# The second-layer attention of one half moved into the steps of the attention before it, with tiles of its own

### Which function is being tuned?

```python
x = x + tanh(g_xattn[0]) * L0_xattn(layernorm(x), ctx)     # 8 heads of 128
x = x + tanh(g_ffn[0])   * L0_ffn(layernorm(x))            # 32 experts, top 2
x = x + tanh(g_xattn[1]) * L1_xattn(layernorm(x), ctx, bias, mask)   # 16 heads of 8
x = x + tanh(g_ffn[1])   * L1_ffn(layernorm(x))            # low rank, gelu
x = x + tanh(g_xattn[2]) * L2_xattn(layernorm(x), ctx, phi)          # one head of 128
x = x + tanh(g_ffn[2])   * L2_ffn(layernorm(x))            # fp8 product, one scale per tensor
x = x + tanh(g_xattn[3]) * L3_xattn(layernorm(x), ctx, mask)         # 16 heads of 8
x = x + tanh(g_ffn[3])   * L3_ffn(layernorm(x))            # 16 experts + shared
# L2_xattn: att = (x Wq' + bq)(ctx Wk' + bk)' / sqrt(128) + c * phi ; softmax(att) (ctx Wv' + bv)
# L2_ffn:   scale = 448 / max(max|t|, 1e-12) over the whole tensor t; q = fp8(t * scale) / scale, for x and weight
# L3_xattn: softmax needs, per token and head, the maximum of 154 scores
```

### Which lines change?

The event list is re-ordered, and tiles and code follow it. The low-rank part, the attention of layer 2 and the norm of the fp8 part of half 0 (q 6, 8, 10) are all laid inside steps 30 to 42; q 7 and q 9 follow behind step 42. The scores of q 8 and 9 are added into `phi` itself and no longer into `scores_sb`; the transposed probabilities go to two tiles of their own (`main2`, `rem2`) and no longer to `pT`. The score maxima of q 12, before a loop outside the list, are events `max 0` to `max 15`, and the norm, turn, query and split of q 13 are placed between them. The maximum over partitions for the fp8 scale is taken by one product of a matrix of ones with a diagonal one, and a reduction of 128 columns on all partitions, and no longer by a transposition, a reduction and a second product.

```diff
 MIDDLE = """
     step 0, expert 8, step 1, expert 9, step 2, expert 10, step 3, expert 11, step 4, expert 12,
     step 5, expert 13, expert 14, step 6, expert 15, step 7, mix 3, step 8, back 3, step 9, add 3, stats 5, step 10,
-    norm 5, turn 5, step 11, project 5, step 12, split 5, step 13, row 5, step 14, step 15, step 16, step 17,
+    norm 5, turn 5, step 11, project 5, split 5, step 12, step 13, step 14, step 15, row 5, step 16, step 17,
     step 18, step 19, step 20, step 21, step 22, step 23, step 24, step 25,
-    step 26, stats 6, step 27, norm 6, turn 6, step 28, step 29, step 30, step 31,
-    head 6, gelu 6, step 32, step 33, step 34, q1 6, step 35, scale 8, step 36, tail 6, step 37, stats 8, step 38,
-    step 39, norm 8, step 40, turn 8, step 41, step 42,
-    stats 7, head 8, norm 7, turn 7, project 8, head 7, gelu 7, exps 8, q1 7, probs 8, tail 7,
-    stats 9, share 8, tail 8, norm 9, turn 9, stats 10, head 9, norm 10, top 10, turn 10, project 9, exps 9, bias 10,
+    step 26, stats 6, step 27, norm 6, turn 6, step 28, step 29, step 30, head 6, step 31, gelu 6, scale 8, step 32,
+    q1 6, step 33, step 34, tail 6, stats 8, step 35, norm 8, turn 8, step 36, head 8, row 8, exps 8, step 37,
+    probs 8, step 38, share 8, tail 8, stats 10, step 39, step 40, norm 10, turn 10, step 41, top 10, bias 10, step 42,
+    stats 7, norm 7, turn 7, head 7, gelu 7, q1 7, tail 7, stats 9, norm 9, turn 9, row 9, head 9, exps 9,
     probs 9, share 9, tail 9, stats 11, norm 11, turn 11, scale 10, tail 10, stats 12, norm 12, turn 12, scale 11, bias 11,
-    project 12, tail 11
+    project 12, split 12, tail 11, stats 13, max 0, row 12, norm 13, max 1, turn 13, max 2, max 3, project 13, max 4,
+    split 13, max 5, max 6, max 7, max 8, row 13, max 9, max 10, max 11, max 12, max 13, max 14, max 15
 """
...
+        am_diag = experts[:, 3456:3584]
...
+        main2, rem2 = experts[:, 3584:4096], parts[0:KR, 0:2, :].rearrange("p a c -> p (a c)").bitcast(F32)
...
             def spread_amax(q):
-                i = int(q == 8)
-                key = ("amax_t", q)
+                key = ("amax_b", q)
                 bank = begin_t(key)
                 pe.wait_ge(am_ready, 1 if q == 8 else 2)
-                end_t(nc.tensor.transpose(bank[0:1, 0:128], am[:, i:i + 1], ident), key)
-                key = ("amax_b", q)
-                bank = begin_t(key)
-                wait_t_read(pe, ("amax_t", q))
-                end_t(mm(bank[:, 0:1], ones[0:1, :], am2[0:1, i:i + 1], start=True, stop=True), key)
+                end_t(mm(bank[:, 0:128], ones[:, :], am_diag, start=True, stop=True), key)
...
                 i = int(q == 8)
-                key = ("amax_t", q)
-                wait_t_full(dve, key)
-                free_t(v.tensor_reduce(am2[0:1, i:i + 1], t_bank(key)[0:1, 0:128], AX.X, ALU.max), key)
-                wait_t_read(dve, key)
+                settle()
+                v.tensor_scalar(am_diag, ident, am[:, i:i + 1], None, ALU.mult).then_inc(am_ready, 1)
                 key = ("amax_b", q)
                 wait_t_full(dve, key)
-                free_t(v.tensor_scalar(fsc[:, 2 + i:3 + i], t_bank(key)[:, 0:1], 1e-12, None, ALU.max), key)
+                free_t(v.tensor_reduce(fsc[:, 2 + i:3 + i], t_bank(key)[:, 0:128], AX.X, ALU.max), key)
                 wait_t_read(dve, key)
+                link(v.tensor_scalar(fsc[:, 2 + i:3 + i], fsc[:, 2 + i:3 + i], 1e-12, None, ALU.max))
...
                     wait_s_full(dve, q, 0)
-                    wait_exp_done(dve, 5, 15)
-                    sc = scores_sb[:, q % 2, :, :]
-                    v.tensor_tensor(sc, slot(q, 0)[:, :, 0:SK], phi[:, TILES * b:TILES * b + TILES, :],
-                                    ALU.add).then_inc(s_free[S_USE[q, 0][0]], 1)
+                    sc = phi[:, TILES * b:TILES * b + TILES, :]
+                    v.tensor_tensor(sc, slot(q, 0)[:, :, 0:SK], sc, ALU.add).then_inc(s_free[S_USE[q, 0][0]], 1)
...
             def copy_rem(q):
                 key = ("rem", q)
+                for saved in parts_saved[0:2]:
+                    act.wait_ge(saved, 16 * (STACKS[5] + 1))
                 wait_t_full(act, key)
-                free_t(copy(pT[0:KR, 1, 0:2, :].rearrange("p a c -> p (a c)"), t_bank(key)[0:KR, :]), key)
+                free_t(copy(rem2, t_bank(key)[0:KR, :]), key)
...
+            def stack_queries(n):
+                for i in QS_AT.get(n, ()):
+                    wait_s_full(act, "qs", i)
+                    copy(qs[0][0:112, 2 * i:2 * i + 2, :].rearrange("p a c -> p (a c)"),
+                         slot("qs", i)[0:112, :, :].rearrange("p g c -> p (g c)")).then_inc(s_free[S_USE["qs", i][0]], 1)
```

More of the change, by code:

```diff
@@ L53 @@
 BESIDE = 8
+TAKES = (5, 12, 13)
+QS_AT = {0: (0, 1), 1: (2,), 2: (3,)}
 AHEAD = 6
@@ L148, in tail_steps, with second_pass_12 @@
     return steps(s, n + 2, tail_end(s)) if q % 2 == 0 else steps(s, second_tail(s), n + tail_end(s))
[L151 to L175, removed]
+def second_pass_12():
+    yield "maxima", 12, 0
+    yield from first_pass(13, 0, 4)
+    yield "exps", 12, 0
+    yield from first_pass(13, 4, 8)
+    yield "exps", 12, 1
+    yield from first_pass(13, 8, 10)
+    yield "values", 12, 0
+    yield from first_pass(13, 10, 12)
+    yield "exps", 12, 2
+    yield from first_pass(13, 12, 14)
+    yield "values", 12, 1
+    yield from first_pass(13, 14, 16)
+    yield "exps", 12, 3
+    yield "maxima", 13, 0
+    yield "values", 12, 2
+    yield "values", 12, 3
+    yield "finish", 12, 0
 MIDDLE = """
@@ L201 @@
 LN_AT = {q: q for q in range(5)}
-LN_AT.update({q: 5 + i for i, q in enumerate([n for what, n in middle_steps() if what == "norm"] + [13, 14, 15])})
+LN_AT.update({q: 5 + i for i, q in enumerate([n for what, n in middle_steps() if what == "norm"] + [14, 15])})
 LN_ORDER = sorted(LN_AT, key=LN_AT.get)
 def last_steps():
-    yield from attn3_steps(12, "tail")
+    yield from second_pass_12()
     yield "stats", 14, 0
@@ L296, in walk @@
     project(0)
-    for q in (*range(4), 12):
-        if q == 12:
-            middle()
+    for q in range(4):
         head(q)
-        if 0 < q < 12:
+        if q > 0:
             tail(q - 1)
@@ L305, in walk @@
             rest(q, i)
+    middle()
     finale()
@@ L365, in middle @@
                 keys.append(("ln", n))
-            if what == "project" and n in (5, 12):
+            if what == "project" and n in TAKES:
                 keys.append(("q", n))
@@ L374, in middle @@
             if what == "scale" and n in (8, 10):
-                keys.extend([("amax_t", n), ("amax_b", n)])
+                keys.append(("amax_b", n))
             if what == "tail":
@@ L411, in s_uses @@
             keys += [(n, i) for i in range(2 if kind(n) == "lowrank" else 1)]
-    keys += [("qs", 0), ("qs", 1), (12, 0), ("qs", 2), (12, 1), ("qs", 3)]
-    keys += [(12, i) for i in range(2, UNITS3)]
+        if what == "max":
+            keys += [("qs", i) for i in QS_AT.get(n, ())] + [(12, n)]
     for what, q, n in last_steps():
@@ L1064, in score_max @@
                 tt, u = n // 4, n % 4
-                if q == 12 and n < 3:
-                    spread_queries(range(0, 2) if n == 0 else range(n + 1, n + 2))
+                if q == 12:
+                    spread_queries(QS_AT.get(n, ()))
                 if n == 0:
@@ L1271, in head @@
                 b, k = q % 2, kind(q)
-                if k == "attn3":
-                    for _, _, n in attn3_steps(q, "head"):
-                        score_max(q, n)
                 if k == "attn":
@@ L1307, in rest @@
                 k = kind(q)
[L1308 to L1311, removed]
+                if k == "attn":
                     run_steps(rest_steps(q, part))
@@ L1384, in tail @@
                         tok = slice(128 * tt, 128 * tt + 128)
-                        mm(bank[:, tok], pT[:, 0, 0:2, :].rearrange("p a c -> p (a c)")[:, tok], v2m[:, b, :],
+                        mm(bank[:, tok], main2[:, tok], v2m[:, b, :],
                            start=True, stop=False)
-                        last = mm(bank[:, tok], pT[0:KR, 1, 0:2, :].rearrange("p a c -> p (a c)")[:, tok],
+                        last = mm(bank[:, tok], rem2[:, tok],
                                   v2r[:, b, :], start=False, stop=True)
@@ L1399, in middle @@
                         turn(n)
-                    elif what == "project" and n in (5, 12):
+                    elif what == "project" and n in TAKES:
                         project(n)
+                    elif what == "max":
+                        score_max(12, n)
                     elif what == "expert":
@@ L1799, in project @@
                     tick(v.tensor_tensor(xs, xs, tg_bias[:, :].unsqueeze(1).broadcast_to([128, TILES, D]), ALU.add))
-                if k == "attn2":
-                    add_row(q)
                 if k in ("attn", "attn3") and q >= 2:
                     take_query(q)
-                    if q != 5:
```

(16 more changed lines are left out.)

### What does the profiler show before the change?

The page is one execution under the profiler, slowest core; times in us unless marked ns, Lnnn a source line. Parts: engine busy times, 40 slices in busy tenths (PEclk is TensorE's granted clock), DMA queues, the critical chain, the costliest instruction groups (busy, mean ns, idle before and its releaser), DMA issues.

```text
span 501.5 us, 5464 instructions
## 1 busy us (share of the span) xinstructions
PE 391.3 (78%) x1726; PEld 208.5 (42%) x1726; DVE 283.6 (57%) x691; ACT 205.7 (41%) x647; POOL 52.8 (11%) x50
## 2 busy tenths in 40 slices
PE   3968888699979896777678687543655988989996
PEld 3757886445434354444443335321221123233332
DVE  2463343744758798757863715448585434377442
ACT  1337663424210178669893141200300348324221
POOL 5014337211000000000000101000000000000000
PEclk9997998989999999657979977555855699999999
DMA  7990000012100533194000003000004000000000
GB/s 252 375 255 1 1 0 2 0 44 58 35 0 22 84 101 103 48 232 129 0 3 0 1 0 141 1 27 0 0 21 89 0 3 3 1 0 1 21 0 22
DMA packets 30692, 26.03 MB, mean 52 GB/s; under 512 B 2177, under 2 KB 29042, under 8 KB 30530
## 3 DMA queue, kind: packets, MB, share of 16 engines
q1 hardware_dynamic: 28904, 24.67, 18.4%
q10 hardware_dynamic: 1760, 1.01, 0.7%
HBM read 23.37 MB, written 2.19 MB: 51 GB/s over the span
## 4 chain that ended last, share of the span: by engine, by line
PE 56%; DVE 18%; ACT 10%; DMA 7%; issue 5%; POOL 2%; SPq 1%; DVEq 0%; ACTq 0%; POOLq 0%
PE psO L1177 9%; PE psS L1205 6%; ACT probs L2148 5%; PE psT L961 3%; DMA parts_scratch<-parts 3%; PE psO L978 2%; PE psS L938 2%; PE psS L1165 2%; PE psS L1194 2%; DMA early<-parts_scratch 2%; PE psS L1075 2%; DVE xn L1547 2%; PE psO L1226 2%; PE psT L1303 2%; DVE stats L1534 2%
## 5 line engine op out<-in xcount | busy, mean ns | idle before, releaser
L2148 ACT ACTIVATE probs<-scores_sb,negmax 128x154 f32<-128x154 f32 x136 | 61.8, 562 | 29.2 <-DVE negmax L1593 27.8
L1177 PE MATMUL psO<-pT,experts 128*128 128x512 f32 x128 | 61.8, 610 | 0.0
L2402 POOL TENSOR_TENSOR rstd<-vareps,expo 128x4 f32<-128x4 f32 x16 | 16.1, 1008 | 347.3 <-DVE vareps L1539 347.3
L1741 DVE TENSOR_TENSOR pT<-psS,xnT 128x1024 f32<-128x1024 f32 x32 | 38.7, 1221 | 22.4 <-PE psS L1165 19.2
L961 PE MATMUL psT<-const,probs 128*128 128x128 f32 x192 | 36.5, 320 | 8.9 <-ACT pT L2028 6.3
L1634 DVE TENSOR_REDUCE negmax<-psS 128x4 f32<-128x616 f32 x32 | 24.4, 795 | 20.1 <-PE psS L1075 19.5
L961 PEld LDWEIGHTS psT<-const,probs 128*128 128x128 f32 x192 | 29.7, 211 | 13.0 <-ACT pT L2028 9.0
L2028 ACT ACTIVATE xnT<-psT 128x512 f32<-128x512 f32 x16 | 9.6, 602 | 61.9 <-PE psT L1303 61.9
L1205 PE MATMUL psS<-xnT,experts 128*128 128x512 f32 x72 | 34.3, 599 | 0.2 <-DVE bias L1847 0.2
L2148 ACT ACTIVATE probs<-psS,negmax 128x154 f32<-128x154 f32 x64 | 26.7, 552 | 16.5 <-DVE negmax L1593 16.5
L1177 PEld LDWEIGHTS psO<-pT,experts 128*128 128x128 f32 x128 | 23.6, 195 | 20.7 <-issue 19.1
(11 more groups left out here) (275 smaller groups left out, 693.2 us busy)
## 6 DMA issues: line engine op xcount, KB each, us to landing
bias<-in_fside SPq DMA_DIRECT2D x8, 1232.0 KB, 9.0
early<-parts_scratch SPq DMA_DIRECT2D x21, 128.0 KB, 4.1
experts<-in_w_exp SPq DMA_DIRECT2D x1, 2048.0 KB, 12.2
parts_scratch<-parts SPq DMA_DIRECT2D x9, 128.0 KB, 1.7
sq<-in_sq SPq DMA_DIRECT2D x1, 704.0 KB, 13.4
phi<-in_phi SPq DMA_DIRECT2D x1, 616.0 KB, 11.0
experts<-in_w1T SPq DMA_DIRECT2D x1, 576.0 KB, 4.1
experts<-in_w3T SPq DMA_DIRECT2D x1, 576.0 KB, 5.1
```

The costliest lines, as they stand in the source:

```text
L1177: last = mm(psO[:, :], w_exp0[:, e, :], weighed[n % 4][:, i, :], start=e == 0, stop=e == E0 - 1)
L1741: v.tensor_tensor(weighed[n % 4], src, xnT[q % 2][:, :].unsqueeze(1).broadcast_to([128, 2, HT]), ALU.mult).then_inc(s_free[S_USE[q, n][0]], 1)
L2148: last = a(probs[:, ring, :, g], src[:, g, 0:SK], ACT.Exp, bias=negmax[:, ring, g:g + 1], accum_out=totals[:, g:g + 1])
```

### What were the times without the change?

| | us |
|---|---|
| median of 3 runs | 501.86 (498.66 to 502.21) |
| the profiled execution | 503.45 |
| its span in the profile | 501.5 |
| PE busy | 391.3 (78%) |
| VectorE (DVE) busy | 283.6 (57%) |
| ScalarE (ACT) busy | 205.7 (41%) |

### What did the forecast say?

The prediction took chains of dependent operations, not an engine, to bound the kernel. It summed +2 (middle), -2.5 (maxima) and -0.4 (single product) to about 501.0 us, range 495 to 507.

### What happened to the run time?

Run time went up by 1.7%.

The changed kernel takes 510.45 us (508.74 to 511.66, 4 runs), the kernel before beside it 502.03 us. The ratio is 1.0166, with a 95% interval of 1.009 to 1.0243: slower by 1.7%, where no change that matters (501.0 us) was forecast. The profiled execution took 509.27 us, with a span of 507.3 us. Beside the first four experiments the kernel before ran 19 times, of which four fell in a slower state (505.99 to 508.84 us) and are left out, so that its median there is 502.63 us.

A forecast was written before the change was run, and what follows sets the result against it.

The forecast's parts named there:

- Half 1 gets a freer way, 7.7 us go: Behind step 42, half 1's stretch from norm statistics to layer-2 exponentials was to take about 28 us in place of 35.4.
- Half 0's attention delays half 1 by about 10 us: 16 us of it, of which some 6 are hidden: Half 0's layer-2 attention, about 16 us ahead of step 42, with some 6 hidden, was to start half 1 10 us later.
- The value product runs at full clock: Half 0's layer-2 value product, now ahead of step 42, was counted at 3.3 us at full clock.
- the score product's 1.3 us: Half 0's layer-2 score product was counted at 1.3 us within the about 16 us of its attention.
- The strongest way to slower: Half 0's value product and half 1's lone low-rank products at half clock add 3 us each, giving 507.5 us.
- The maxima order gives 2.5 us: At the last attention, norm and split among the maxima remove half 1's wait for its queries' DRAM trip, gaining 2.5 us.
- The single product for the fp8 maximum gives 0.4 us: Taking the maximum for the fp8 scale with a single product was to gain about 0.4 us.
- The balance of +2 us for the middle: Half 1 starts some 10 us later but its way shortens by 7.7 us, so the middle loses about 2 us.

The follow-up runs named there:

- the first four experiments: Changed kernel with insertion alone undone, 496.05 us; insertion alone kept, 514.28; gelu made a plain copy, 506.91; steps 38 to 42 and half 1's start first, 499.65.

### Why was the prediction wrong?

**The main cause.** The insertion of half 0's layer-2 attention ahead of the last steps of half 1's layer-1 attention costs 14.4 us: with it alone undone (half 0's low-rank part, layer-2 attention and fp8 norm back in their old places) the kernel took 496.05 us in place of 510.45. With it kept and the split of q 5 and the maxima order as before, it took 514.28 us, 11.7 us over the kernel before beside it (502.63). The new order of the last attention's maxima gives back 7.1 us without the insertion (503.18 to 496.05) and 3.8 us beside it (514.28 to 510.45). So 14.4 less 7.1, or 11.7 less 3.8, leaves 7 to 8 us, beside the measured loss of 8.4 us.

**Why the insertion costs.** In the traces half 1's norm statistics of the low-rank part start 20.0 us later, counted from the last exponential of layer 1, and the way from there to the last attention's query is only 6.3 us shorter. Before, half 0's attention ran in the waits of half 1's low-rank part. The steps that it was moved into had almost nothing left to run beside it (TensorE stood idle for 4.34 us while ScalarE took half 0's exponentials; before, for 1.14 us), and it stood ahead of half 1's last product and addition on engines that run in order. With those steps and half 1's start set first, and all the rest kept, the kernel took 499.65 us: 10.8 of the 14.4 us are the order of the streams, with the clock that goes with it, and not the work. The other 3.6 us were not taken apart; two more table loads of 1.28 us each are among the candidates, and with a plain copy in place of gelu, so that no table changes, the changed kernel took 506.91 us.

**Points of the prediction.**

- "Half 1 gets a freer way, 7.7 us go": right in mechanism, measured 6.3 us (35.4 to 29.05 us between half 1's statistics and its layer-2 exponentials). The missing 1.3 us is as long as the table load of 1.28 us that now stands ahead of those exponentials, and that the prediction doesn't name.
- "Half 0's attention delays half 1 by about 10 us: 16 us of it, of which some 6 are hidden": right in kind, and this is the step that failed: its size. Half 1 started 20.0 us later. From the score product to half 1's statistics there are 24.3 us and not 16: the value product took 5.8 and not 3.3, the score product 2.4 and not 1.3, a table load of 1.3 wasn't counted, and transpositions, copies and two pieces of half 1 took 4.3 and not 2; the last 1 us or so is half 1's addition of 0.5 us and small gaps. The earlier start gave 3.6 us (21.9 to 18.3 between the last exponential and the score product), and 0.6 us lay between score product and half 1's statistics before: 4.2 hidden, not 6.
- "The value product runs at full clock" was the assumption behind 2.5 us of this; the score product's 1.3 us was also a time at full clock. The strongest way to slower that the prediction named was half clock on half 0's value product and on half 1's low-rank products, 3 us each. The first half of it came: 5.8 us, at a granted clock of 0.50; even in its old place the value product had taken 4.6 us and not 3.3. The second didn't: half 1's first low-rank product takes 5.6 us and took 6.2, the second takes 3.6 us in both. The named 507.5 us is also 0.5 us more than its sum, 501.0 and 6.
- "The maxima order gives 2.5 us": right direction, too small. It gave 3.8 us beside the insertion and 7.1 us without. As foretold, the wait of 2.09 us for DRAM went and the stacking of half 0's maxima became the limit (the first product of half 0's second pass now waits 1.95 us for it), and half 1's maxima start 3.0 us behind half 0's last one, and no longer 5.3. But half 0's own maxima also got shorter, from 30.4 to 26.2 us behind the query.
- "The single product for the fp8 maximum gives 0.4 us": not there. From the maximum am to the scale it took 2.35 us and takes 2.30. One of the two products and a reduction went, but the product spans 128 columns (0.77 us), and a diagonal matrix and a separate maximum came.

The balance of +2 us for the middle was the small difference of two large terms, of which one was off by 1.3 us and the other by 10. The measured balance is +13.7 us.

**What stays open.** Why the new maxima order is worth 7.1 us without the insertion and 3.8 us with it was not isolated. The traces point to the clock: the stretch from the last attention's query to half 0's last maximum takes 25.9 us without the insertion and 26.2 us with it in the new order, but in the old order 30.4 us before, 31.1 us with the insertion and 33.1 us with neither, at granted clocks of 0.67, 0.66 and 0.55. How much of the 14.4 us is the TensorE clock alone wasn't tried either. The value product shows 2.6 us of it (5.8 against 3.2 us), the score product 1.1 us (2.4 against 1.3 us).

### What carries over to other kernels?

When two chains share in-order engines, moving one chain earlier pays only where the other still has independent work to run beside it; count the work left in the place of arrival, and look at what the moved chain now stands ahead of. If a block must be inserted, put the other chain's last, short steps first, and fill waits from both sides. Take a product's duration for the clock that it will find in its new place, not the one at which a row shows it, and count a table load each time two functions begin to alternate.

### What did the runs show of the hardware?

The granted TensorE clock of the place of arrival fell with the move. Windows of the kernel before (from the last exponential of layer 1 to half 1's statistics) and of the changed one (the last 25 us of the same way) (stretch, length, PE, PEld, DVE, ACT and POOL busy, granted clock, DMA):

```profile
262.90:285.40 22.50, 19.02 (x114) 9.44 (x107) 10.22 (x33) 7.51 (x17) 1.01 (x1) 0.95 0.00 1
```

```profile
277.00:302.40 25.40, 17.92 (x83) 10.55 (x82) 9.02 (x27) 5.79 (x17) 1.01 (x1) 0.57 0.00 1
```

0.95 is nearly all at 2.4 GHz, 0.57 mostly at 1.2 GHz. Over the whole way the clock is 0.70 in the changed kernel and 1.00 with the insertion undone. The same 16 small products took 5.8 us at 0.50 behind a softmax wait, and 3.2 us at 1.00 right behind 6.25 us of large products. The Trainium skill, "TensorE: Matmul & The Clock Gate", section "What's actually happening", says that the throttled state is the default and activity releases it; the trace agrees, with 0.50 behind the wait and 1.00 behind the large products.

A table load did not hide in ScalarE's idle time where it stood behind the wait of the function that needed it. ScalarE in the changed kernel, waiting for the maxima, which ended at 282.18:

```profile
282.26 1.28 ACT L2128 ACT_TABLE_LOAD   x1 [4.44 <-DVE negmax L1813]
283.55 0.56 ACT L2128 ACTIVATE probs<-phi,negmax 128x154 f32<-128x154 f32 x1
```

ScalarE had been idle for 4.44 us, and yet the load came after the wait. Ahead of gelu of half 1, by contrast, the load at 307.52 ran under the low-rank product that ends 5 us later, and cost nothing visible: ScalarE waited another 2.37 us for that product. Why the two loads stand on different sides of their waits the traces don't show. With a plain copy in gelu's place, and so no change of table, the kernel was 3.5 us faster by the medians, and 4.1 us in the traces up to the last attention's query, 1.2 to 1.4 us for each of the three loads on the chain. The Trainium skill, "ScalarE: Activation LUTs", section "What ACT_TABLE_LOAD costs", gives about 1283 ns for the load and a drain of about 1380 ns on top, 2.66 us in all. The load agrees. Of the second part the traces show nothing: here the exponential starts 0.01 us behind the load, and in the kernel before the load at 298.42 starts 0.02 us behind the end of ScalarE's last copy, with the exponential again 0.01 us behind it. The measured 1.2 to 1.4 us a load decide.
